# A macaron transformer layer on one core: weight waits moved to the first products, attention weights loaded by columns, and new engine orders in the opening

**Trace summary.** One profiled execution on the slowest core, in us unless ns is written; L12 is line 12 of the kernel. 1 busy time (PEld: TensorE's weight loads), 2 busy tenths in 40 slices (PEclk: granted clock), 3 DMA queues, 4 the chain that ended last, 5 costly groups with the idle time before them and its releaser, 6 DMA issues.

```text
span 577.5 us, 13669 instructions
## 1 busy us (share of the span) xinstructions
PE 556.5 (96%) x4364; PEld 528.7 (92%) x4364; DVE 419.9 (73%) x1207; ACT 379.5 (66%) x1013; POOL 373.2 (65%) x410
## 2 busy tenths in 40 slices
PE   7779999999999999999999999999999999899997
PEld 4778999999999999999999999999999999789997
DVE  3686986859867695867867697767868698698533
ACT  4543893479836896379935897368934897479422
POOL 1645562886849775795839875697749877545322
PEclk9897999999999999999999999999999999999999
DMA  7340000250005200160004300070003400000001
GB/s 227 115 132 2 2 1 20 70 151 2 20 18 151 67 18 0 55 182 0 18 18 117 101 17 1 21 200 15 18 18 87 131 0 0 19 1 2 1 1 37
DMA packets 28090, 29.70 MB, mean 51 GB/s; under 512 B 2976, under 2 KB 25888, under 8 KB 28064
## 3 DMA queue, kind: packets, MB, share of 16 engines
q1 hardware_dynamic: 28064, 29.37, 18.3%
HBM read 8.39 MB, written 2.10 MB: 18 GB/s over the span
## 4 chain that ended last, share of the span: by engine, by line
PE 77%; DVE 7%; SPq 5%; issue 4%; ACT 2%; POOL 2%; DMA 2%; POOLq 0%; ACTq 0%; DVEq 0%
PE bank L979 51%; PE bank L988 9%; PE bank L1113 6%; PE bank L1083 5%; SPq L296 3%; PE bank L1108 3%; PE bank L1079 2%; SPq L285 2%; DVE hid L860 1%; DVE q_t L754 1%; ACT hid L602 1%; DMA q_t<-rotated 1%; DMA eye_sb<-in_eye 1%; POOL out_lo L342 1%; DVE qkv_lo L675 1%
## 5 line engine op out<-in xcount | busy, mean ns | idle before, releaser
L427 POOL TENSOR_TENSOR probs<-probs,inv_sum 128x512 f32<-128x512 f32 (+1 forms) x64 | 93.9, 1470 | 54.0 <-DVE inv_sum L828 53.9
L570 ACT ACTIVATE probs<-probs,neg_max 128x128 f32<-128x128 f32 (+1 forms) x256 | 113.2, 450 | 3.9 <-DVE neg_max L818 3.7
L436 POOL TENSOR_TENSOR hid_lo<-hid,hid_hi 128x512 fp32r<-128x512 f32 x64 | 82.8, 1298 | 33.7 <-ACT hid_hi L610 33.0
L979 PE MATMUL bank<-xf_t_hi,gate_hi 128*128 128x256 f32 x256 | 75.1, 293 | 6.9 <-DVE gate_lo L673 3.8
L979 PE MATMUL bank<-down_hi,hid_hi 128*128 128x256 f32 x256 | 72.9, 285 | 1.3 <-POOL hid_lo L436 1.2
L979 PE MATMUL bank<-xf_t_hi,up_hi 128*128 128x256 f32 x256 | 72.9, 285 | 0.0
L979 PE MATMUL bank<-down_hi,hid_lo 128*128 128x256 f32 x256 | 71.8, 280 | 0.0
L979 PE MATMUL bank<-xf_t_hi,up_lo 128*128 128x256 f32 x256 | 71.8, 280 | 0.0
L979 PE MATMUL bank<-down_lo,hid_hi 128*128 128x256 f32 x256 | 71.8, 280 | 0.0
L979 PE MATMUL bank<-xf_t_lo,up_hi 128*128 128x256 f32 x256 | 71.8, 280 | 0.0
L979 PE MATMUL bank<-xf_t_lo,gate_hi 128*128 128x256 f32 x256 | 71.6, 280 | 0.0
(11 more groups left out here) (142 smaller groups left out, 1809.3 us busy)
## 6 DMA issues: line engine op xcount, KB each, us to landing
q_t<-rotated SPq DMA_DIRECT2D x96, 128.0 KB, 2.6
k_t<-rotated_k SPq DMA_DIRECT2D x48, 128.0 KB, 2.6
x_in<-in_x SPq DMA_DIRECT2D x7, 256.0 KB, 2.7
out<-y_out SPq DMA_DIRECT2D x7, 256.0 KB, 2.1
probs<-in_w_qkv SPq DMA_DIRECT2D x4, 384.0 KB, 3.7
probs<-in_w_gate SPq DMA_DIRECT2D x2, 512.0 KB, 6.7
probs<-in_w_up SPq DMA_DIRECT2D x2, 512.0 KB, 7.6
probs<-in_w_down SPq DMA_DIRECT2D x2, 512.0 KB, 4.5
```

The lines of the kernel that those rows point to most:

```text
L427: nc.gpsimd.tensor_tensor(part, part, inv_sum[:, slot].unsqueeze(2).broadcast_to([P, GROUP, keys]), ALU.mult).then_inc(p_done, 1)
L436: nc.gpsimd.tensor_tensor(hid_lo[:, slot].rearrange("p c n -> p (c n)"), hid[:, slot], hid_hi[:, slot].rearrange("p c n -> p (c n)").bitca ...
L570: last = nc.scalar.activation(part, part, ACT.Exp, bias=neg_max[:, slot, g:g + 1], scale=-1.0, accum_out=row_sum[:, slot, g:g + 1])
L979: last = nc.tensor.matmul(dst, a[x], b[y], start=start and i == 0, stop=stop and i == 2, skip_group_check=shared)
```

**Old kernel.**

| | before |
|---|---|
| median of 3 runs | 579.7 us (578.04 to 580.93) |
| profiled execution, its own time | 579.26 us |
| its span in the profile | 577.5 us |
| TensorE busy, matmuls | 556.5 us (96%) |
| VectorE / ScalarE / GpSimd busy | 419.9 / 379.5 / 373.2 us |
| mean granted TensorE clock | 0.991 |

**Computes.**

```python
x = x + 0.5 * ffn(layernorm(x), w_gate, w_up, w_down)
x = x + attention(layernorm(x), gamma, w_qkv, w_out)
x = x + 0.5 * ffn(layernorm(x), w_gate, w_up, w_down)

def ffn(x, w_gate, w_up, w_down):          # hidden size 1024
    return (silu(x @ w_gate.T) * (x @ w_up.T)) @ w_down.T

def attention(x, gamma, w_qkv, w_out):     # 16 query heads, 4 key/value heads of 64
    x_n = x / max(norm(x), 1e-12) * 16 * gamma
    q, k, v = split(x_n @ w_qkv)
    q, k = rope(q), rope(k)
    return softmax(causal(q @ k.T / 8)) @ v @ w_out
```

**Change tried.** Four things change, all in the opening. The attention weights' pieces are ordered by column half first and then by row chunk. The identity is loaded ahead of the first weight piece, and gamma and the second input behind piece 4 and not behind piece 3. TensorE's waits for weight pieces move out of its list into the jobs: each of the first gate, up, down, qkv and projection products waits for the very piece that it reads. The lists of jobs of the opening on GpSimd, ScalarE, VectorE and TensorE are put in new orders; the jobs themselves are the same. Loop and ending are untouched.

```diff
--- before.py
+++ after.py
@@ -233,7 +233,7 @@
         pieces = [piece(w, dst, (every, every, h)) for h in halves for w, dst in ((w_gate, gate_w), (w_up, up_w))]
         pieces += [piece(w_down, down_w, (every, h, every)) for h in chunk_halves]
         pieces += [piece(w_qkv, qkv_w, (every, slice(k, k + 1), slice(i, i + width)), k)
-                   for k in range(KC) for i in (0, width)]
+                   for i in (0, width) for k in range(KC)]
         pieces += [piece(w_out, out_w, (every, h, every)) for h in chunk_halves]
         W_GATE_UP, W_QKV, W_ALL = 4, 6 + 2 * KC, len(pieces)
 
@@ -260,13 +260,12 @@
                 return array[bass.ds(m, 1)].rearrange("o (t p) d -> p (o t) d", p=P)
 
             sp.dma_start(x2[:], rows(x, 0)).then_inc(x0_loaded, 16)
+            sp.dma_start(eye_sb[:], eye).then_inc(eye_in, 16)
             for i, (src, _, _) in enumerate(pieces):
                 if i >= 4:
                     sp.wait_ge(*lo_done(i - 4))
                 sp.dma_start(stage(i), src).then_inc(w_in[i % 4], 16)
-                if i == 0:
-                    sp.dma_start(eye_sb[:], eye).then_inc(eye_in, 16)
-                if i == W_GATE_UP - 1:
+                if i == 4:
                     sp.dma_start(gamma_sb[:], gamma).then_inc(gamma_in, 16)
                     sp.dma_start(x_in[:], rows(x, 1)).then_inc(x_loaded, 16)
                 if i == W_QKV - 1:
@@ -451,12 +450,12 @@
 
             c["T0"] = -1
 
-            powers(), hidden_lo(), split_lo(4), powers(), split_lo(5), hidden_lo(), hidden_lo(), hidden_lo()
-            powers(True), split_lo(10), split_lo(11), row_add("opening", 0, 0), row_add("opening", 0, 1)
-            row_add("opening", 0, 2), row_add("opening", 1, 0), row_add("opening", 1, 1), hidden_lo(), hidden_lo()
+            powers(), hidden_lo(), split_lo(4), hidden_lo(), split_lo(5), powers(), hidden_lo(), hidden_lo()
+            powers(True), hidden_lo(), split_lo(10), row_add("opening", 0, 0), row_add("opening", 0, 1)
+            row_add("opening", 0, 2), row_add("opening", 1, 0), row_add("opening", 1, 1), split_lo(11), hidden_lo()
             pool.wait_ge(x_sent, turn.at(x_sent, 16))
-            row_add("opening", 1, 2), normalise(), normalise(), normalise(), normalise(), normalise(), hidden_lo()
-            normalise(), normalise(), hidden_lo(), normalise(), powers(True)
+            row_add("opening", 1, 2), normalise(), normalise(), normalise(), normalise(), hidden_lo(), normalise()
+            normalise(), hidden_lo(), normalise(), normalise(), powers(True)
 
             c["T"] += TRANSPOSES["opening"]
             c["OT"] += JOBS["OT"]
@@ -613,14 +612,14 @@
 
             c["T0"], c["D"] = -1, 1
 
-            split_hi(0), normal_rows(x2), x_hi(xf_t), split_hi(1), split_hi(2), tanh(), split_hi(3), hidden_hi()
-            tanh(), split_hi(4), tanh(), hidden_hi(), split_hi(5), normal_rows(x_in), split_hi(6), split_hi(7)
-            tanh(), hidden_hi(), hidden_hi(), x_hi(xf_t), split_hi(8), split_hi(9), tanh(), split_hi(10), keep_x1()
-            normal_rows(x1_next, True), tanh(), x_hi(xa_t), split_hi(11), q_hi(0, 0), hidden_hi(), q_hi(0, 1)
-            hidden_hi(), k_hi(0), q_hi(1, 1), tanh(), q_hi(1, 0), exps(), exps(), k_hi(1), exps(), hidden_hi()
-            p_hi(0, 0), p_hi(1, 0), exps(), exps(), outputs_hi(), p_hi(2, 0), exps(), p_hi(3, 0), p_hi(4, 1), tanh()
-            exps(), p_hi(4, 0), outputs_hi(), hidden_hi(), p_hi(5, 1), p_hi(5, 0), exps(), p_hi(6, 1), p_hi(6, 0)
-            outputs_hi(), p_hi(7, 0), p_hi(7, 1), normal_rows(x1_next, True), outputs_hi(), x_hi(xa_t)
+            normal_rows(x2), split_hi(0), x_hi(xf_t), split_hi(1), split_hi(2), tanh(), split_hi(3), hidden_hi()
+            tanh(), split_hi(4), tanh(), hidden_hi(), split_hi(5), tanh(), split_hi(6), split_hi(7), hidden_hi()
+            normal_rows(x_in), hidden_hi(), split_hi(8), x_hi(xf_t), split_hi(9), tanh(), split_hi(10), keep_x1()
+            normal_rows(x1_next, True), hidden_hi(), x_hi(xa_t), tanh(), hidden_hi(), q_hi(0, 0), q_hi(0, 1)
+            split_hi(11), k_hi(0), q_hi(1, 1), q_hi(1, 0), exps(), tanh(), exps(), k_hi(1), exps(), p_hi(0, 0)
+            exps(), p_hi(1, 0), hidden_hi(), exps(), p_hi(2, 0), exps(), outputs_hi(), p_hi(3, 0), tanh(), exps()
+            p_hi(4, 1), p_hi(4, 0), hidden_hi(), outputs_hi(), p_hi(5, 1), p_hi(5, 0), exps(), p_hi(6, 1)
+            p_hi(6, 0), outputs_hi(), p_hi(7, 0), p_hi(7, 1), normal_rows(x1_next, True), outputs_hi(), x_hi(xa_t)
 
             c["Y"] += NT
             c["D"] += 1
@@ -902,21 +901,21 @@
             c["T0"] = -1
 
             dve.wait_ge(x0_loaded, turn.at(x0_loaded, 16))
-            statistics(x2), split_lo(0), x_lo(xf_t), split_lo(1), gate_product(), up_product(), gate_product()
-            up_product(), split_lo(2), first_statistics(), split_lo(3), gate_product(), up_product(), split_lo(6)
-            split_lo(7), gate_product(), up_product(), x_lo(xf_t), split_lo(8), split_lo(9)
-            ffn_residual(x1_next, x2), attention_statistics(), gate_product(), unit_shift(), up_product()
-            gate_product(), x_lo(xa_t), up_product()
+            statistics(x2), x_lo(xf_t), split_lo(0), split_lo(1), split_lo(2), gate_product(), up_product()
+            gate_product(), up_product(), split_lo(3), gate_product(), up_product(), first_statistics()
+            gate_product(), split_lo(6), up_product(), x_lo(xf_t), split_lo(7), ffn_residual(x1_next, x2)
+            attention_statistics(), gate_product(), up_product(), unit_shift(), split_lo(8), split_lo(9), x_lo(xa_t)
+            gate_product(), up_product()
             dve.wait_ge(rope_in, turn.at(rope_in, 32))
             dve.wait_ge(x_sent, turn.at(x_sent, 16))
             row_products(0, 0), row_products(0, 1), row_products(0, 2), row_products(1, 0), q_lo(0, 0)
             row_products(1, 1), q_lo(0, 1), k_lo(0), row_products(1, 2), mask_max(0), mask_max(1), q_lo(1, 1)
-            mask_max(0), mask_max(1), gate_product(), q_lo(1, 0), mask_max(0), inverse(), mask_max(1), inverse()
-            up_product(), k_lo(1), inverse(), mask_max(0), mask_max(1), p_lo(0, 0), mask_max(0), p_lo(1, 0)
-            mask_max(1), mask_max(0), inverse(), mask_max(1), inverse(), outputs_lo(), p_lo(2, 0), mask_max(0)
-            mask_max(1), inverse(), p_lo(3, 0), p_lo(4, 1), gate_product(), mask_max(0), up_product(), mask_max(1)
-            p_lo(4, 0), inverse(), outputs_lo(), p_lo(5, 1), p_lo(5, 0), inverse(), p_lo(6, 1), p_lo(6, 0)
-            outputs_lo(), ffn_residual(x1_next, x_in), attention_statistics(), p_lo(7, 0), p_lo(7, 1), unit_shift()
+            mask_max(0), mask_max(1), inverse(), q_lo(1, 0), mask_max(0), inverse(), mask_max(1), k_lo(1)
+            mask_max(0), gate_product(), mask_max(1), inverse(), p_lo(0, 0), up_product(), inverse(), mask_max(0)
+            mask_max(1), mask_max(0), p_lo(1, 0), inverse(), mask_max(1), mask_max(0), p_lo(2, 0), mask_max(1)
+            outputs_lo(), inverse(), gate_product(), p_lo(3, 0), up_product(), inverse(), p_lo(4, 1), p_lo(4, 0)
+            mask_max(0), mask_max(1), outputs_lo(), p_lo(5, 1), p_lo(5, 0), ffn_residual(x1_next, x_in), inverse()
+            attention_statistics(), p_lo(6, 1), p_lo(6, 0), outputs_lo(), p_lo(7, 0), p_lo(7, 1), unit_shift()
             attention_residual(x2, 0), outputs_lo(), x_lo(xa_t), attention_residual(x2, 1)
 
 
@@ -993,6 +992,8 @@
             def x_transposes(use):
 
                 pe.wait_ge(xn_ready, turn.at(xn_ready, c["LN"] + 1))
+                if c["LN"] == 0:
+                    pe.wait_ge(eye_in, turn.at(eye_in, 16))
                 transposes([xn[:, t, k * P:k * P + P] for k in range(KC) for t in range(NT)])
                 c["LN"] += 1
                 c[use] = c["T"]
@@ -1011,6 +1012,8 @@
 
                 if t == 0 and i == 0:
                     pe.wait_ge(t_lo, turn.at(t_lo, c["xa"]))
+                if c["Q"] in (0, 1):
+                    weight(W_QKV - KC * (2 - c["Q"]) + 1)
                 if t == 0 and i < 2:
                     pe.wait_ge(y_used, turn.at(y_used, c["Y"] - 1 + i))
                 elif t == 1 and i < 2:
@@ -1118,6 +1121,8 @@
             def projection(t, jp):
 
                 pe.wait_ge(o_lo, turn.at(o_lo, c["O0"] // 2 + 2 * t + jp + 1))
+                if c["Y"] == 0:
+                    weight(W_ALL - 1)
                 if jp == 0:
                     pe.wait_ge(s_used, turn.at(s_used, 2 * c["S"]))
                 for k in range(jp, OC, 2):
@@ -1136,12 +1141,21 @@
                                        [x[:, k] for x in xf_t], k == 0, k == KC - 1)
                 return last
 
+            def weight(i):
+
+                semaphore, count = lo_done(i)
+                pe.wait_ge(semaphore, turn.at(semaphore, count))
+
             def gate():
                 pe.wait_ge(t_lo, turn.at(t_lo, c["ff"]))
+                if c["F"] < PAIRS and c["F"] % 2 == 0:
+                    weight(c["F"])
```

(42 more changed lines are left out.)

**After the run.** Run time went down by 1.2%.

The change makes the kernel faster: 572.98 us against 579.98 us (medians of five runs each), ratio 0.9879, 95% interval 0.9858 to 0.99. That is 7.0 us or 1.2 per cent less. The profiled execution after took 573.25 us, its span is 571.5 us (before 577.5), and its mean granted clock is 0.997 (before 0.991).

A forecast was written before the change was run, and what follows sets the result against it. TensorE was taken to bound the kernel (matmuls 96% of the span), with only the opening movable. Gains of 1.5 + 1.9 + 4.7 - 0.6 = 7.5 us, less about 1 us for attention, gave 573.2 us, range 568.5 to 578.5.

The forecast's parts named there:

- The term for the clock: TensorE in the opening: shorter waits should keep the clock at 2.4 GHz, 4.7 us won.
- The wait for the third piece: TensorE's 3.8 us opening wait goes, some 2.3 us for the fourth piece comes instead: 1.5 us won.
- The wait for the attention rows: TensorE's 3.2 us wait for normalised rows falls to about 1.3 us: 1.9 us won.
- The first part: Clock at 40 to 50 us: about 3.0 us of work lost at half speed should be won back.
- The second part: Clock at 20 to 30 us: some 1.7 us of work lost at half speed should be won back.
- shorter waits should keep the clock: Step for TensorE's opening: with shorter waits the clock stays at 2.4 GHz, 4.7 us won.
- The first product: First gate product: starts 0.6 us later, since VectorE splits the first weight piece only after x_lo.
- The attention part: Attention part of the opening: about 1 us taken off, as VectorE is nearly full and may leave gaps.
- The strongest way to a slower kernel: Opening: first- and fourth-piece waits halve the clock, attention products starve; all given back plus 3 us, 583 us; slower 0.08.

**Why the prediction was right.**

The forecast was 573.2 us in a range of 568.5 to 578.5 us; 572.98 us were measured. The direction, the size and the two main mechanisms hold. The term for the clock was twice too large, and smaller errors the other way made up for most of it.

**The main cause.** In the kernel before, two operations of VectorE with both operands in SBUF stood behind a GpSimd split of a weight piece. The first, the split of the third weight piece, made TensorE wait 3.8 us. About 1.8 us of that is the time that it stood behind GpSimd (it took 3.02 us, the same split alone 1.22 us); the rest is its late place in VectorE's list, and the move ahead takes away both. The second, the first step of the attention rows' statistics, on two columns, took 2.32 us and not 0.16, made TensorE wait 3.2 us, and half speed until 50 us followed. Two single moves in the kernel before, that split ahead of the first gate product and GpSimd's output-weight split held until the attention rows are normalised, gave 572.9 us (ratio 0.9876, interval 0.9853 to 0.99), the same as the whole change (0.9879). Alone they gave 3.2 us (ratio 0.9944, 576.59 us) and 3.8 us (0.9935, 576.1 us), together 7.2 us: they add, as far as intervals of 1.2 to 1.5 us either way can tell. What is left of the change (TensorE's new list, the waits moved into the jobs, the early identity, the attention weights by columns) brings no net gain that these runs can resolve. That is not the same as no effect: five of six runs of the kernel with the two moves alone had a mean clock of 1.000, all five of the changed kernel 0.997, so something in the rest costs clock and something else gains about as much. None of its parts but the order of the first split was tried by itself.

**The wait for the third piece** was forecast to shrink by 1.5 us: 3.8 us gone, 2.3 us for the fourth piece instead. It was 2.0 us, so 1.7 were won (3.78 less 2.04). The forecast that the fourth piece would meet GpSimd's split in its turn was right: its split took 3.04 us and ended 1.07 us after that split.

**The wait for the attention rows** was forecast to fall to 1.3 us, 1.9 us won; it fell to 1.0 us, 2.2 us won. The reverse experiment bears out the cause: with GpSimd's split put back directly behind the powers, in the changed kernel, the first statistics step took 2.25 us, the wait 3.17 us, and the kernel 577.02 us, 4.1 us of the gain given back.

**The clock** was forecast to give 4.7 us: 3.0 us behind the rows' wait and 1.7 us between 20 and 30 us. The first part came, in the trace: the granted clock of 40 to 50 us rose from 0.66 to 1.00. Its price in time is nearer to 2.4 us than to 3.0. From the transposes of the attention rows to the first product of the loop the kernel before took 55.20 us; with three idle products in its wait for the rows, so that the clock held and the rows still came last, 52.74 us. (That kernel's median was only 1.6 us lower, ratio 0.9972, interval 0.9957 to 0.9987, but its mean clock also rose by 0.004 only, 2.3 us: a single trace does not tell how long the half speed lasts in the others.) The second part did not come. The step of the prediction that failed is "shorter waits should keep the clock": behind the first wait, which the change lengthened from 1.5 to 2.59 us, the clock was at half from 12.6 to 16.0 us, 1.7 us of work, just what the kernel before lost between 20 and 30 us. With the first split moved back this wait was 1.43 us and the clock held there, but it was at half behind the next wait, of 2.04 us, and the time stayed 572.97 us. With one GpSimd split moved back instead, the same waits of 2.59 and 2.02 us cost no clock in the trace. So the loss stayed in two of three traces, and what decides where it falls is open.

**The first product** was forecast 0.6 us later, because the first weights are split only after the rows' low part. It came at 12.03 and not at 11.59 us, 0.44 us later. The wait itself grew by 1.1 us, which the order of the splits explains: with the first split moved back it was 1.43 us. The warm-up products (idle ones on a tile of zeros) ended 0.7 us earlier; 0.5 us of that is the wait for the identity, now gone. The rest, and so the 0.44 us, is within what executions differ by: in three traces with the identity first they took 7.13, 7.56 and 8.49 us.

**The attention part** was forecast to lose about 1 us. From the first attention product to the loop the kernel before took 51.72 us, of which the first 2.5 us at half speed, and the kernel after 51.41 us, with none. Without the half speed some 50.5 us were to be expected (51.72 less half of 2.5), so 0.9 us were lost. Measured from the rows' transposes, 53.48 us against the 52.74 us of the old lists without half speed, it is 0.7 us. New waits of 0.5 and 0.3 us, on VectorE's o_t_lo and neg_max, stand there.

**The sum.** The forecast was 1.5 + 1.9 for the two waits, 4.7 for the clock, less 0.6 for the first product and 1 for the attention part: 6.5 us. The traces have 1.7 + 2.2 for the two waits, 2.4 for the clock, less 0.4 and less 0.7; with 0.6 us from smaller waits ahead of the rows and 0.2 us in the loop, which nobody forecast, that is the 6.0 us between the spans. The 7.0 us between the medians are more because the two profiled executions lay on either side of their medians. The right total is in part luck: the clock's term was 2.3 us too large, and the others together made up for most of it.

The strongest way to a slower kernel that the forecast named, half speed behind the waits for the first and the fourth piece and starved attention products, at 583 us, happened in small: of the two waits the first cost clock, and the attention products lost 0.7 to 0.9 us.

**The shared port.** In these traces a VectorE operation with two operands in SBUF (the on-chip memory) that starts during a GpSimd split waits for its end. A split then ends about 1.1 us behind GpSimd's (23.14 against 22.07 us in the changed kernel, 21.45 against 20.36 us in the kernel before), near its own bare time of 1.22 us; the two-column statistics step ended 0.02 us behind it (41.99 against 41.97 us in the kernel before). The Trainium skill, SBUF — State Buffer, section "SBUF: two separate sides", has it so: the read and write ports that the two engines share are an exclusive lock, held for a whole instruction, and an operation of VectorE with two SBUF inputs needs it when the one of GpSimd reads SBUF. These traces agree, also on the other side: a product with one operand in PSUM (the memory of TensorE's results) took 0.68 us beside a running GpSimd operation.

**What to carry to other kernels.**

Look for short VectorE operations with two SBUF operands on the critical path and place GpSimd's long SBUF operations before or behind them; here one wait on GpSimd, for the result of such a chain, was worth 3.8 us of 580, and moving one split ahead another 3.2 us. When a clock loss follows a wait of TensorE, price the wait and the clock apart (a filler of idle products that is shorter than the wait does it), and do not count a clock gain behind one wait while another long one stays near it. Before a change of whole lists is credited, try its one or two moves that touch the longest waits by themselves: here they gave the whole change's time. And read how long a clock loss lasts from the clocks of many runs, since one trace can show it twice as long as the next.

**What the runs showed of the hardware.**

The granted clock does not answer to the length of one wait alone. In the profiled executions half speed (1.2 GHz) came with waits of TensorE of 3.8, 3.2 and 2.59 us, and it could begin inside the wait or up to 1.5 us behind it. A wait of 2.59 us was followed by it in the changed kernel and not in the one with a later GpSimd split moved back. A 2.04 us wait for the fourth piece cost nothing in the changed kernel and 3.4 us at half speed when the first wait had been shortened. Nor is its length settled by the wait: behind 3.8 us it lasted 3.4 us in two traces (the kernel before, and the one with GpSimd's output-weight split held) and 6.8 us in the two with fillers further on, and behind 3.2 or 3.3 us it lasted 6.8 us in the kernel before and 3.4 us with one split moved. The Trainium skill, TensorE: Matmul & The Clock Gate, section "Part 1: The HAM clock gate (the "warmup" mystery)", says that the monitor runs free of the kernel and looks at how busy the engine has been recently, so that the place of a transition varies; that the same wait costs clock in one trace and not in the next fits this, and no run here shows the monitor itself.

The cost of the clock in time is less than the clock that is missing. Over 33 runs of the kernel before, the mean granted clock was between 0.988 (8 runs, mean 580.8 us) and 0.997 (3 runs, mean 577.97 us): 0.009 of 578 us is 5.2 us of full-speed clock, and the times differ by 2.8 us. In the one stretch where it can be read, behind the wait for the attention rows, 6.0 us at half speed (3.0 us of work) cost 2.5 us, and another 0.8 us of half speed lay inside the wait, where it costs nothing. The clock explains only part of the 4.7 us by which single runs of this kernel differ: the 13 runs with a mean clock of 0.994 still lie between 577.4 and 580.2 us.

Products of zeros hold the clock as others do: the idle products are on a tile of zeros, and behind three of them the clock was 1.00. Each of them, 512 columns in float32, is two instructions and takes 0.9 us (2.74 us for three).
